# Two stages of graph attention: the first softmax's mask moved from TensorE to VectorE, context in narrower tiles, and new instruction orders

### What is the reference?

```python
q = heads(x @ Wq + bq); k = heads(x @ Wk + bk); v = heads(x @ Wv + bv)
scores = einsum('bhqd,bhkd->bhqk', q, k) / sqrt(64)
bias = where(adj, 0.0, -9.0e15)[:, None]
probs = softmax(scores + bias, axis=-1)
ctx = einsum('bhqk,bhkd->bhqd', probs, v)
return ctx @ Wf + bf
```

### What does the change do?

- The two masking matmuls per unit (a diagonal of -9e15 times the inverted adjacency, accumulated under the scores of three heads at once) go, and with them `negib`. The mask is now a 0/1 byte.
- The scores come out negated and divided by 2^53 (`QSCALE`). In place of one maximum over the six heads, six `tensor_tensor_reduce` instructions add the mask, multiply by 2^53, write the result back in place and take the minimum. The exponential is taken with scale -1.
- The maximum has a semaphore for each bank of three heads, where it had one for both.
- Context is made in 12 matmuls of 32 output rows per unit, where it was made in 6 of 64.
- All five order texts are new (about 340 lines). TensorE's has 61 `warm` steps, where it had 87, and none between the first real work and unit 28's; 35 of them stand ahead of the first projection, where there were 27. From unit 1 on `context` of a unit stands right behind `scores` of the next one, mostly.

The diff without the order texts:

```diff
 AH, DH = 6, 64
 GH, DG = 12, 32
 GB = 4
-NEG = -9000000000000000.0
+FAR = 2.0 ** 53
+QSCALE = -DH ** -0.5 / FAR
 EPS = 1e-5
 WARM = 5
 ROW = 5 * D + DG
...
         bg = rows[:, :, 5 * D:5 * D + DG]
         ident = sb("ident", [128, 128])
         identb = sb("identb", [128, 128], bf16)
-        negib = sb("negib", [128, 128], bf16)
         selc = sb("selc", [96, GH])
         masked = sb("masked", [128, 1])
         mhalf = sb("mhalf", [128, 1])
...
         a_q01, a_k01, a_qk2 = sem("a_q01"), sem("a_k01"), sem("a_qk2")
         a_w, a_ptG = sems("a_w", 3), sems("a_ptG", 3)
         a_eG, a_eT, a_ptT = sems("a_eG", 6), sems("a_eT", 2), sems("a_ptT", 2)
-        d_xTl, d_yTl, d_cTl, d_v, d_mT, d_rT = (sem("d_" + n) for n in "xTl yTl cTl v mT rT".split())
+        d_xTl, d_yTl, d_cTl, d_v, d_rT = (sem("d_" + n) for n in "xTl yTl cTl v rT".split())
+        d_mT = sems("d_mT", 2)
         d_y0, d_st, d_mv, d_y = (sem("d_" + n) for n in "y0 st mv y".split())
         d_h, d_gb, d_terms, d_sd = (sem("d_" + n) for n in "h gb terms sd".split())
         d_pred, d_mG = sems("d_pred", 3), sems("d_mG", 3)
...
         bc = lambda ap, n: ap.unsqueeze(len(ap.shape)).to_broadcast(list(ap.shape) + [n])
         half = lambda v: v // GRAPHS
         x_T_tile = lambda v: t3(tail[:, v, :] if v < NTAIL else xT[:, (v - NTAIL) % NXS, :])
-        not_adjacent = nota[:, :, :].bitcast(f8)
 
 
         weight_slot = lambda c: slots[c if c < WSLOTS else c - WSLOTS]
...
                 split3(bank["v_proj", v][:, 0:D], xTh[:, :, s, :], xTl[:, :, s, :], Wv, v).then_inc(p_v, 1)
 
             def scores(v):
-                if v == 0:
-                    pe.wait_ge(d_consts, 1)
-                if v == 0 or v == 2:
-                    pe.wait_ge(d_nota, v // 2 + 1)
                 pe.wait_ge(a_q01, v + 1)
                 pe.wait_ge(a_k01, v + 1)
                 pe.wait_ge(a_qk2, v + 1)
-                for b in range(2):
-                    if v > 0:
+                if v > 0:
+                    for b in range(2):
                         pe.wait_ge(a_ptT[b], v)
-                    mm(S[:, b * 512:b * 512 + D], negib[:, :],
-                       not_adjacent[:, v % GRAPHS, :].unsqueeze(1).to_broadcast([128, 3, 128]), start=True, stop=False)
                 for f in range(KT):
                     for b in range(2):
                         done = mm(S4[:, b, f, :], qT[64 * b:64 * b + 64, v // 2 % NQ, f, v % 2, :],
-                                  kT[64 * b:64 * b + 64, v // 2 % NQ, f, v % 2, :], start=False, stop=(f == KT - 1))
+                                  kT[64 * b:64 * b + 64, v // 2 % NQ, f, v % 2, :], start=True, stop=True)
                 done.then_inc(p_s, 1)
 
             def probs_T(v, b):
...
                     pe.wait_ge(*freed["context", v])
                 ps = bank["context", v]
                 for f in range(KT):
-                    for b in range(2):
-                        a = 2 * f + b
-                        done = mm(ps[64 * b:64 * b + 64, f * 128:(f + 1) * 128], va[:, v % NVA, a * DH:(a + 1) * DH],
-                                  ptT[:, 3 * b + f, :], start=True, stop=True)
+                    for c in range(4):
+                        n = f * 128 + 32 * c
+                        done = mm(ps[32 * c:32 * c + 32, f * 128:(f + 1) * 128], va[:, v % NVA, n:n + 32],
+                                  ptT[:, 3 * (c // 2) + f, :], start=True, stop=True)
                 done.then_inc(p_ctx, 1)
 
             def out_proj(v):
...
                     act.wait_ge(p_s, v - 2 * NQ + 1)
                 for f in range(2):
                     done = av(qT[:, v // 2 % NQ, f, :, :], pairs(bank["q_T_01", v][:, f * 256:(f + 1) * 256]), ACT.Identity,
-                              bias=bq[:, half(v), f:f + 1], scale=DH ** -0.5)
+                              bias=bq[:, half(v), f:f + 1], scale=QSCALE)
                 done.then_inc(a_q01, 2)
 
             def k_out_01(v):
...
                 if v >= 2 * NQ:
                     act.wait_ge(p_s, v - 2 * NQ + 1)
                 ps = bank["qk_T_2", v]
-                av(qT[:, v // 2 % NQ, 2, :, :], pairs(ps[:, 0:256]), ACT.Identity, bias=bq[:, half(v), 2:3], scale=DH ** -0.5)
+                av(qT[:, v // 2 % NQ, 2, :, :], pairs(ps[:, 0:256]), ACT.Identity, bias=bq[:, half(v), 2:3], scale=QSCALE)
                 av(kT[:, v // 2 % NQ, 2, :, :], pairs(ps[:, 256:512]), ACT.Identity, bias=bk[:, half(v), 2:3]).then_inc(a_qk2, 2)
 
             def att_exp(v, b):
-                act.wait_ge(d_mT, v + 1)
+                act.wait_ge(d_mT[b], v + 1)
                 for s in range(3 * b, 3 * b + 3):
-                    done = av(pT[:, s, :], S4[:, b, s % 3, :], ACT.Exp, bias=mT[:, s:s + 1], accum_out=lT[:, s:s + 1])
+                    done = av(pT[:, s, :], S4[:, b, s % 3, :], ACT.Exp, bias=mT[:, s:s + 1], scale=-1.0,
+                              accum_out=lT[:, s:s + 1])
                 done.then_inc(a_eT[b], 1)
 
             def probs_T_out(v, b):
...
                 vec.tensor_copy(identb[:, :], ident[:, :])
                 vec.memset(mhalf[:, :], -0.5)
                 vec.memset(minus[:, :], -1.0)
-                vec.tensor_scalar(negib[:, :], ident[:, :], NEG, None, ALU.mult)
                 vec.memset(masked[:, :], -999.0)
                 for i in range(NSD):
                     vec.memset(sd[0:96, i, :], 0.0)
...
 
             def scale_bq(_):
                 dve.wait_ge(s_cols, 16)
-                vec.tensor_scalar(bq, bq, DH ** -0.5, None, ALU.mult).then_inc(d_bq, 1)
+                vec.tensor_scalar(bq, bq, QSCALE, None, ALU.mult).then_inc(d_bq, 1)
 
             def masks(c):
 
                 dve.wait_ge(s_adj, 16)
                 part = slice(0, 2) if c == 0 else slice(2, GRAPHS)
-                vec.tensor_scalar(not_adjacent[:, part, :], nota[:, part, :], -1.0, 1.0, ALU.mult, ALU.add,
-                                  saturate=False).then_inc(d_nota, 1)
+                vec.tensor_scalar(nota[:, part, :], nota[:, part, :], 0.0, None, ALU.is_equal).then_inc(d_nota, 1)
 
             def weight_low(c):
                 dve.wait_ge(a_wh, c + 1)
...
                     dve.wait_ge(p_ctx, v - NVA + 1)
                 vec.tensor_tensor(va[:, v % NVA, :], bank["v_proj", v][:, 0:D], bv[:, half(v), :], ALU.add).then_inc(d_v, 1)
 
-            def att_max(v):
+            def att_max(v, b):
+
+                if v == 0 or v == 2:
+                    dve.wait_ge(d_nota, v // 2 + 1)
                 dve.wait_ge(p_s, v + 1)
-                vec.tensor_reduce(mT[:, :].rearrange("p (b j) -> p b j", b=2), S4, AX.X, ALU.max, negate=True).then_inc(d_mT, 1)
+                for s in range(3 * b, 3 * b + 3):
+                    s_ = S4[:, b, s % 3, :]
+                    done = vec.tensor_tensor_reduce(s_, s_, nota[:, v % GRAPHS, :], FAR, 3.0e38, ALU.add, ALU.min,
+                                                    mT[:, s:s + 1])
+                done.then_inc(d_mT[b], 1)
 
             def att_reciprocal(v):
                 for b in range(2):
...
 
-            parts = dict(mask=mask, gat_max=gat_max)
+            parts = dict(att_max=att_max, mask=mask, gat_max=gat_max)
...
```

More of the change, by code:

```diff
@@ L26 @@
 warm@12:0 warm@13:0 warm@14:0 warm@15:0 warm@16:0 warm@17:0 warm@18:0 warm@19:0 warm@20:0 warm@21:0 warm@22:0
[L27 to L85, removed]
@@ L86 @@
-src_dst@24:0 probs_T1@26 warm@44:5 weighted_T@23:5 y_T@25:2 probs_T0@26 o_back@23:1 x_T@29:0 logits2@24:4 logits1@24:3
-context@26:5 logits0@24:2 h_proj@25:0 scores@27 gate_proj@25:5 gat_probs_T1@24:3 k_T_01@29:0 gat_probs_T2@24:1
-gat_probs_T0@24:4 q_T_01@29:5 weighted_T@24:2 src_dst@25:3 out_proj@26:1 o_back@24:4 qk_T_2@29:0 logits0@25:5
-logits2@25:2 logits1@25:3 probs_T1@27 y_T@26:4 probs_T0@27 x_T@30:1 v_proj@29:0 context@27:4 scores@28
-gat_probs_T1@25:3 h_proj@26:4 gat_probs_T0@25:5 gate_proj@26:1 out_proj@27:0 v_proj@30:4 gat_probs_T2@25:1
@@ L91 @@
-src_dst@26:5 probs_T1@28 warm@45:2 weighted_T@25:2 y_T@27:3 probs_T0@28 o_back@25:4 x_T@31:5 logits2@26:1 logits1@26:0
-context@28:2 logits0@26:3 h_proj@27:5 scores@29 gate_proj@27:2 gat_probs_T1@26:0 k_T_01@31:5 gat_probs_T2@26:4
-gat_probs_T0@26:1 q_T_01@31:2 weighted_T@26:3 src_dst@27:0 out_proj@28:4 o_back@26:1 qk_T_2@31:5 logits0@27:2
-logits2@27:3 logits1@27:0 probs_T1@29 y_T@28:1 probs_T0@29 v_proj@31:4 context@29:5 h_proj@28:1 gat_probs_T1@27:0
-gate_proj@28:5 gat_probs_T0@27:2 scores@30 out_proj@29:1 gat_probs_T2@27:0 src_dst@28:5 warm@46:2 warm@47:2
@@ L96 @@
-weighted_T@27:2 warm@48:4 o_back@27:4 y_T@29:3 logits2@28:5 logits1@28:0 logits0@28:2 probs_T1@30 probs_T0@30
-h_proj@29:1 context@30:3 gate_proj@29:4 gat_probs_T1@28:0 scores@31 out_proj@30:1 gat_probs_T0@28:3 src_dst@29:2
-gat_probs_T2@28:0 warm@49:4 warm@50:4 warm@51:4 warm@52:4 weighted_T@28:4 y_T@30:5 o_back@28:0 logits0@29:2
-logits2@29:3 logits1@29:1 probs_T0@31 probs_T1@31 h_proj@30:4 context@31:5 gate_proj@30:0 gat_probs_T1@29:4
```

(66 more changed lines are left out.)

508 lines of the change are left out of this document (260 added, 248 removed).

### What does the profiler show before the change?

One profiled execution on the slowest core, in us unless ns is written; L12 is line 12 of the kernel. 1 busy time (PEld: TensorE's weight loads), 2 busy tenths in 40 slices (PEclk: granted clock), 3 DMA queues, 4 the chain that ended last, 5 costly groups with the idle time before them and its releaser, 6 DMA issues.

```text
span 591.4 us, 15229 instructions; the slowest of 8 cores (586.4 to 591.4 us)
## 1 busy us (share of the span) xinstructions
PE 559.7 (95%) x4995; PEld 496.0 (84%) x4995; DVE 458.5 (78%) x891; ACT 477.6 (81%) x1741; POOL 308.3 (52%) x486
## 2 busy tenths in 40 slices
...
DMA packets 15549, 26.42 MB, mean 45 GB/s; under 512 B 3056, under 2 KB 13552, under 8 KB 15472
## 3 DMA queue, kind: packets, MB, share of 16 engines
...
## 4 chain that ended last, share of the span: by engine, by line
PE 48%; DVE 19%; ACT 14%; issue 11%; POOL 5%; DMA 2%; DVEq 0%; SPq 0%; POOLq 0%; ACTq 0%
PE W L586 7%; PE W L588 6%; PE W L587 6%; ACT L L894 5%; PE W L746 4%; DVE W L1066 3%; ACT pT L846 3%; DVE mG L1075 3%; PE S L666 3%; PE W L687 2%; PE W L760 2%; PE W L577 2%; PE W L597 2%; DMA ident<-in_c_ident 2%; PE W L579 2%
## 5 line engine op out<-in xcount | busy, mean ns | idle before, releaser
L894 ACT ACTIVATE L<-W,mG 128x128 f32<-128x128 f32 x384 | 138.6, 393 | 10.7 <-DVE mG L1075 10.3
L1172 POOL TENSOR_TENSOR hw<-th,rows 128x768 f32<-128x768 f32 x32 | 59.3, 1852 | 92.4 <-ACT th L878 88.9
L894 ACT ACTIVATION_READ_ACCUMULATOR L<-W,mG 128x1 f32 x384 | 89.3, 232 | 0.0
L1156 POOL TENSOR_TENSOR pT<-pT,rT 128x384 f32<-128x384 f32 x64 | 56.6, 898 | 55.3 <-DVE rT L993 55.3
L1066 DVE COPY_PREDICATED_SCALAR W<-nota,masked 128x512 f32 x96 | 69.9, 745 | 12.1 <-ACT W L883 12.0
L846 ACT ACTIVATE pT<-S,mT 128x128 f32<-128x128 f32 x192 | 70.3, 410 | 6.3 <-DVE mT L988 6.3
L902 ACT ACTIVATE ptG<-W 128x512 f32<-128x512 f32 x96 | 60.3, 641 | 7.1 <-PE W L746 7.1
L1075 DVE TENSOR_REDUCE mG<-W 128x4 f32<-128x512 f32 x96 | 63.9, 682 | 0.4
L746 PE MATMUL W<-ident,L 128*128 128x128 f32 x384 | 57.2, 276 | 4.1 <-issue 2.0
L883 ACT ACTIVATE W<-W 128x512 f32<-128x512 f32 x96 | 55.3, 601 | 4.0 <-PE W L736 3.9
L1201 POOL TENSOR_TENSOR tail<-gate,tail 128x384 f32<-128x384 f32 x32 | 32.5, 1014 | 43.1 <-DVE tail L1101 43.1
...
## 6 DMA issues: line engine op xcount, KB each, us to landing
...
```

Source lines behind the costliest of these rows:

```text
L894: done = av(L[:, v % NL, a, :], bank[f"logits{t}", v][:, i * 128:(i + 1) * 128], ACT.Exp, bias=mG[:, v % NG, a:a + 1], accum_out=lG[:, v % ...
L1156: g.tensor_tensor(p_, p_, bc(rT[:, 3 * b:3 * b + 3], 128), ALU.mult).then_inc(g_pn[b], 1)
L1172: g.tensor_tensor(hw[:, :, :], th[:, :].unsqueeze(1).to_broadcast([128, 2, D]), wsd[:, half(v), :].rearrange("p (s n) -> p s n", s=2), ALU ...
```

### What were the times without the change?

| | before |
|---|---|
| median of 3 runs | 591.58 us |
| profiled execution, its span on the slowest core | 591.4 us |
| spans of the 8 cores | 586.4 to 591.4 us |
| TensorE matmul (PE) busy | 559.7 us, 95% |
| VectorE (DVE) busy | 458.5 us, 78% |
| ScalarE (ACT) busy | 477.6 us, 81% |
| GpSimd (POOL) busy | 308.3 us, 52% |
| matmuls of the warm steps | 30.0 us, 435 instructions |
| granted TensorE clock, slowest core | 0.992 of full speed |

### Faster or slower?

Run time went down by 1.7%.

The changed kernel takes 581.77 us, a median of 4 runs, beside 591.58 us for the kernel before on the same chip, a median of 3; the ratio is 0.9833, with a 95% interval from 0.9815 to 0.985. That is 9.9 us less (591.58 x 0.0167). Here and in the experiments a run is left out where the cores of a die show a lower granted clock than the others and a longer time, as in a fourth run of the kernel before, of 643.76 us.

A forecast was written before the change was run, and what follows sets the result against it. The prediction took TensorE, 99% busy from 300 to 400 us, to bound the kernel. From 591.6 us it took 12 (TensorE's net) and 3 (new orders) and added 1 (denser VectorE): about 578 us, range 567 to 593 us.

The forecast's parts named there:

- TensorE bounds the kernel, and what leaves its list leaves the time: Whole kernel: TensorE, 99% busy from 300 to 400 us, sets the time, as long as no other engine takes over.
- 0.43 us per unit on the chain: TensorE's chain of waits: removing the two masking matmuls takes 0.43 us off each unit.
- 12 us net: TensorE: masking matmuls removed, less context's loss of about 0.05 us, nets 0.38 us per unit, 12 us in 32 units.
- VectorE's addition, six combined instructions in place of one maximum: VectorE: six at about 288 ns, 1.73 us for 0.947 us, add 0.78 us per unit, 25 us, off the chain at first.
- The strongest way to the other side: VectorE: a combined instruction costs some 450 ns, adding 56 us; the kernel takes about 599 us; no separate chance given.
- Context in 32-row tiles: TensorE's context matmuls: priced by the GAT sum's 0.86 us against 0.81 us in 64-row tiles, losing about 0.05 us.
- give back 3 us from 100 to 300 us: New orders, without warm steps there: recover 3 us of TensorE's 10 us idle time from 100 to 300 us.
- to cost 1 us: VectorE, more densely packed after the change: costs the kernel 1 us.

### Why was the prediction right in its sum and wrong in its terms?

The prediction was 578 us, in a range from 567 to 593 us; the kernel took 581.77 us, 9.9 us less than before where 13.6 us less was forecast. A steady unit below is the mean time of a unit between the first score matmuls of units 18 and 28; a core does 32 units.

**The main cause of the outcome.** The 9.9 us come from the moved mask and the new orders together; neither alone gives them. With only the mask moved, in the old orders, the kernel took 595.45 us, 1.0062 of before (+3.7 us). With only the new orders and the narrower context tiles, and the mask still on TensorE, it took 589.02 us, 0.9949 (-3.0 us). With both it is 0.9833 (-9.9 us). The steady unit says where: 16.85 us before, 16.90 us with the mask moved alone, 16.26 us with the orders alone, 16.18 us with both.

**"TensorE bounds the kernel, and what leaves its list leaves the time": this step failed.** It rested on TensorE's 99% busy share. With the two masking matmuls simply left out of the kernel before, and nothing put in their place, 0.43 us per unit or 13.6 us in all were freed, and the kernel took 588.04 us, 0.9945 of before: 3.3 us came back. With the warm steps (matmuls whose result nobody reads) in the middle of the list left out, 0.31 us per steady unit, it took 592.66 us, 1.0008 of before: nothing. TensorE was 99% busy in all of these (99.11%, 98.88% and 98.66% from 360 to 460 us on one core), since a 128x128 transpose is recorded as 276 ns long while the next may start after 110 ns, so that short waits between them show as work. The Trainium skill, "Perfetto Trace Analysis", section "Identifying the Most-Contended Engine", says that matmul busy time is not a good measure of how near TensorE is to its limit; these runs agree.

**"0.43 us per unit on the chain" was read from one unit and counted for all.** The order before repeats every two units, 33.7 us. On the cores read, the chain of waits runs for 17.9 us of these over ScalarE's exponentials and VectorE's steps without a piece of TensorE, and it holds the masking matmuls once: on the slowest core 7.1 us of their 13.6 us in the whole run. So the trace of the kernel before spoke against the step, though the chain is no price either: it holds a warm step in the middle, and leaving those out gave nothing.

**The price of the masking matmuls, 0.43 us per unit, was right as TensorE time.** They held it for 13.6 us by the distance from matmul to matmul. The step from there to the kernel's time was wrong: 12 us net were booked, and the move brought 6.9 us in the new orders (0.9949 to 0.9833) and cost 3.7 us in the old ones. In the new orders the masking matmuls are worth 6.8 us of the 13.6 (0.9949 with them, 0.9834 without any mask), half of their time.

**VectorE's addition, six combined instructions in place of one maximum, was forecast at 0.78 us per unit, 25 us in all, off the path.** It measured 0.57 us and 18.4 us: at 288 ns a head was priced too high, as the combined instructions follow each other every 0.25 us. That it costs nothing in the whole time is true in the new orders only: with the mask left out altogether there, so that VectorE keeps its one maximum, the kernel took 582.00 us, 0.9834 of before, the same as the changed kernel, with a steady unit about 0.1 us shorter and a longer end. In the old orders it costs 6.9 us (0.9945 without a mask, 1.0062 with the moved one). The strongest way to the other side, a combined instruction of 450 ns and 599 us (by a VectorE 86% busy, where its rows show at most 85%), did not come about, though with the old orders the kernel did become slower, at a price per head well under that.

**Context in 32-row tiles was forecast to lose 0.05 us per unit and gained a little:** 0.79 us on the chain in 32-row tiles, 0.81 us in 64-row tiles. The forecast rested on one piece of the GAT sum in 32-row tiles, 0.86 us on the chain; by the distances between its matmuls it held TensorE for 0.79 us per unit in the kernel before. The error is under 3 us in 32 units.

**The orders were forecast to give back 3 us from 100 to 300 us and to cost 1 us.** By themselves, with the mask still on TensorE, they give 3.0 us, near the forecast, but by large terms that nearly cancel. As means over the cores, the stretch from the scores of unit 0 to those of unit 31 takes 485.9 us with them, 27.1 us less than the 513.0 us before. Against that the first scores begin 11.2 us later (33.8 us for 22.6 us), and from the last scores to the end it is 13.2 us longer (65.9 us for 52.7 us). The end is longer as the new orders let the GAT stages run further behind (a reading of the traces, no run tested it): the GAT sum of unit 24 begins 57.2 us behind that unit's scores before the change and 76.9 us with it. Neither end was in the sum, although the diff showed the loads and warm steps of the start in a new order. With only the start re-laid (among other things the fourth weight's load goes ahead of the 976 KB of the second pair's bias rows, the copy of k ahead of that weight's rounding, and 27 warm steps stand there for 35), the changed kernel took 576.55 us, 0.9738 of before: 5.6 us came back. Its first scores began 10.3 us earlier, and the stretch behind them was 6.5 us longer: a part of the 27.1 us is the late start made up.

So the range held the time partly by luck: an overstated gain (the masks) and an understated one (the orders' shorter unit) met losses that were left out (the start and the end).

**Open:** which waits form the closed chain of the steady unit, in the old orders and in the new, was not isolated. The chain of waits names ScalarE and VectorE for half of each two units in the old ones, and in the changed kernel it has 34% VectorE, 23% TensorE and 13% GpSimd over the whole run; these are readings, and no run made an exponential or a step of VectorE faster. Which part of the re-laid start gives the 5.6 us is open too. How much of the orders' own 3.0 us is the narrower context was not run; by its duration it is at most 1 us.
